# Self attention with scores as (x G) x^T, G = Wq Wk^T made on the chip, in place of separate Q and K projections

## The diff under test

G = Wq Wk^T is made once, in front of batch 0: both weights are transposed on TensorE from the raw loads through the four banks that later hold scores and outputs, split into hi and lo, multiplied, and G is split as well. In each batch A = x G takes the place of Q and K, and the scores are A times x^T with the hi and lo parts of x that are already there. Since x is now read by the scores, the split of the next batch's x (GpSimd's rounding, VectorE's subtraction) waits for the scores; on VectorE it stands between the first and the second query bank. GpSimd's root moves between the two experts of a batch. In batch 0, V comes ahead of A.

```diff
-        w_hi = m.sb("w_hi", [128, NW, KD, 512], F32R)
-        w_lo = m.sb("w_lo", [128, NW, KD, 512], F32R)
+        w_hi = m.sb("w_hi", [128, 4, KD, 512], F32R)
+        w_lo = m.sb("w_lo", [128, 4, KD, 512], F32R)
...
-        qk_hi = m.sb("qk_hi", [128, 2, KD, S], F32R)
-        qk_lo = m.sb("qk_lo", [128, 2, KD, S], F32R)
+        a_hi = m.sb("a_hi", [128, KD, S], F32R)
+        a_lo = m.sb("a_lo", [128, KD, S], F32R)
...
+        def av_bank(n):
+            return ring[n]
+        def next_bank(n):
+            return ring[(0, 1, 2, 3, 1, 2)[n]]
+        def av_jobs(b):
+            a, v = [("a", 0), ("a", 1)], [("v", 0), ("v", 1)]
+            return v + a if isinstance(b, int) and b == 0 else a + v
+        def a_last(b):
+            return av_job(b) + (3 if isinstance(b, int) and b == 0 else 1)
+        GROUPS = 3 * KD
+        def g_place(n):
+            return (WQT, WKT, G)[n // KD], n % KD
...
                 if n >= 3:
-                    sp.wait_ge(w_lo_done, n - 2)
+                    sp.wait_ge(g_full, (n - 2) * KD)
                 sp.dma_start(w_raw[:, n % 3], w_dram[n].rearrange("(t p) n -> p t n", p=128))\
...
             def split_x(b):
                 if not is_int(b, 0):
-                    pool.wait_ge(ring_full, qkv_job(b - 1) + 6)
+                    pool.wait_ge(scores_ready, b)
                 pool.wait_ge(xT_loaded, (b + 1) * 16)
                 own_instruction(pool, waits_alone)
...
+            def body(b):
+                if not is_int(b, B - 1):
+                    split_x(b + 1)
                 for i in range(E // B):
-                    e = b * (E // B) + i
                     for half in range(2):
-                        split_expert(e, half, not (is_int(b, B - 1) and i == E // B - 1))
-
+                        split_expert(b * (E // B) + i, half, not (is_int(b, B - 1) and i == E // B - 1))
+                    if i == 0:
+                        root(b)
+            make_identity(pool, ident[:], ident_done)
...
+            def group_hi(n):
+                slot, t = g_place(n)
+                act.wait_ge(g_full, n + 1)
+                act.copy(w_hi[:, slot, t, :], g_bank[n % KD][:, :]).then_inc(g_hi_done, 1)
...
+            for n in range(2 * KD):
+                group_hi(n)
+            weight_hi(2, WV)
+            for n in range(2 * KD, GROUPS):
+                group_hi(n)
+            av_hi(0, "v")
+            weight_hi(3, WXQ)
+            av_hi(0, "a")
+            weight_hi(4, WXQ + 1)
...
+            def group_lo(n):
+                slot, t = g_place(n)
+                dve.wait_ge(g_hi_done, n + 1)
+                dve.tensor_tensor(w_lo[:, slot, t, :], g_bank[n % KD][:, :], as_f32(w_hi[:, slot, t, :]), ALU.subtract)\
+                    .then_inc(g_out, 1)
...
                 if not is_int(b, 0):
-                    queries(b - 1, range(3))
+                    queries(b - 1, range(1))
+                if not is_int(b, B - 1):
+                    split_x(b + 1)
+                if not is_int(b, 0):
+                    queries(b - 1, range(1, 3))
...
                                       ALU.subtract, ALU.mult).then_inc(x1_ready, 1)
                 if not is_int(b, B - 1):
-                    qkv_lo(b + 1)
-                if not is_int(b, B - 2, B - 1):
-                    split_x(b + 2)
+                    av_lo(b + 1)
...
+            split_x(0)
+            for n in range(2 * KD):
+                group_lo(n)
+            weight_lo(2, WV, 1)
+            for n in range(2 * KD, GROUPS):
+                group_lo(n)
+            av_lo(0, "v")
+            weight_lo(3, WXQ, 2)
+            av_lo(0, "a")
+            weight_lo(4, WXQ + 1, 3)
...
-            def qkv(b):
+            def open_group(n):
+                if n >= KD:
+                    pe.wait_ge(g_out, n - KD + 1)
+            def weight_transposed(n):
+                open_group(n)
+                for t in range(KD):
+                    last = pe.transpose(g_bank[n % KD][:, t * 128:(t + 1) * 128],
+                                        w_raw[:, n // KD, t, (n % KD) * 128:(n % KD + 1) * 128], ident[:])
+                last.then_inc(g_full, 1)
+            def weight_product(n):
+                open_group(n)
+                cols = slice((n % KD) * 128, (n % KD + 1) * 128)
+                for t in range(KD):
+                    last = matmul3(pe, g_bank[n % KD][:, :], w_hi[:, WQT, t, cols], w_lo[:, WQT, t, cols],
+                                   w_hi[:, WKT, t, :], w_lo[:, WKT, t, :], t == 0, t == KD - 1)
+                last.then_inc(g_full, 1)
+            def av(b):
                 pe.wait_ge(xT_lo_done, b + 1)
-                for n in range(4):
-                    open_bank(qkv_job(b) + n)
-                    if is_int(b, 0):
-                        pe.wait_ge(w_lo_done, n // 2 + 1)
-                    bank = bank_of(qkv_job, b, n)
-                    for f in range(2):
-                        cols = slice((2 * (n % 2) + f) * 128, (2 * (n % 2) + f + 1) * 128)
+                for n, (kind, i) in enumerate(av_jobs(b)):
+                    open_bank(av_job(b) + n)
+                    bank = av_bank(n)
+                    if kind == "a":
+                        if is_int(b, 0):
+                            pe.wait_ge(g_out, GROUPS)
+                        for f in range(2):
+                            cols = slice((2 * i + f) * 128, (2 * i + f + 1) * 128)
+                            for t in range(KD):
+                                last = matmul3(pe, bank[:, f * S:(f + 1) * S], w_hi[:, G, t, cols], w_lo[:, G, t, cols],
+                                               xT_hi[:, t, :], xT_lo[:, t, :], t == 0, t == KD - 1)
+                    else:
+                        if is_int(b, 0):
+                            pe.wait_ge(w_lo_done, 1)
                         for t in range(KD):
-                            last = matmul3(pe, bank[:, f * S:(f + 1) * S], w_hi[:, n // 2, t, cols],
-                                           w_lo[:, n // 2, t, cols], xT_hi[:, t, :], xT_lo[:, t, :],
-                                           t == 0, t == KD - 1)
-                    last.then_inc(ring_full, 1)
-                for j in range(2):
-                    open_bank(qkv_job(b) + 4 + j)
-                    if is_int(b, 0):
-                        pe.wait_ge(w_lo_done, 3)
-                    for t in range(KD):
-                        last = matmul3(pe, bank_of(qkv_job, b, 4 + j)[0:QT, :],
-                                       xT_hi[:, t, j * QT:(j + 1) * QT], xT_lo[:, t, j * QT:(j + 1) * QT],
-                                       w_hi[:, 2, t, :], w_lo[:, 2, t, :], t == 0, t == KD - 1)
+                            last = matmul3(pe, bank[0:QT, :],
+                                           xT_hi[:, t, i * QT:(i + 1) * QT], xT_lo[:, t, i * QT:(i + 1) * QT],
+                                           w_hi[:, WV, t, :], w_lo[:, WV, t, :], t == 0, t == KD - 1)
                     last.then_inc(ring_full, 1)
...
-                pe.wait_ge(ring_out, ring_done(qkv_job(b) + 3))
+                pe.wait_ge(ring_out, ring_done(a_last(b)))
                 if not is_int(b, 0):
                     pe.wait_ge(exp_done, b * 2)
                 for j in range(2):
                     for t in range(KD):
                         last = matmul3(pe, s_bank[0:QT, j * S:(j + 1) * S],
-                                       qk_hi[:, 0, t, j * QT:(j + 1) * QT], qk_lo[:, 0, t, j * QT:(j + 1) * QT],
-                                       qk_hi[:, 1, t, :], qk_lo[:, 1, t, :], t == 0, t == KD - 1)
+                                       a_hi[:, t, j * QT:(j + 1) * QT], a_lo[:, t, j * QT:(j + 1) * QT],
+                                       xT_hi[:, t, :], xT_lo[:, t, :], t == 0, t == KD - 1)
                 last.then_inc(scores_ready, 1)
...
-                    qkv(b + 1)
-
-            qkv(0)
+                    av(b + 1)
+            pe.wait_ge(ident_done, 2)
+            for w in range(2):
+                pe.wait_ge(w_loaded[w], 16)
+                for n in range(w * KD, (w + 1) * KD):
+                    weight_transposed(n)
+            pe.wait_ge(g_out, 2 * KD)
+            for n in range(2 * KD, GROUPS):
+                weight_product(n)
+            av(0)
             batches(pe, body)
...
```

More of the change, by code:

```diff
@@ L169, in self_attention @@
     NW = 5
+    G, WV, WXQ = 0, 1, 2
+    WQT, WKT = 2, 3
     with ExitStack() as stack:
@@ L202, in self_attention @@
         o_bank = [m.bank(f"o{n}") for n in range(2)]
+        g_bank = [s_bank, pT_bank, *o_bank]
         ident_done = m.sem("ident_done")
@@ L206, in self_attention @@
         w_hi_done, w_lo_done = m.sem("w_hi_done"), m.sem("w_lo_done")
+        g_full, g_hi_done, g_out = m.sem("g_full"), m.sem("g_hi_done"), m.sem("g_out")
         xT_loaded, xT_hi_done, xT_lo_done = m.sem("xT_loaded"), m.sem("xT_hi_done"), m.sem("xT_lo_done")
@@ L219, in self_attention, with av_job @@
```

(140 more changed lines are left out.)

## What the kernel has to compute

```
def attn(X, W_Q, W_K, W_V):                    # X (8, 224, 512), W_* (512, 512)
    Q = einsum('bnd,de->bne', X, W_Q)
    K = einsum('bnd,de->bne', X, W_K)
    V = einsum('bnd,de->bne', X, W_V)
    A = softmax(einsum('bne,bme->bnm', Q, K) / sqrt(512), axis=-1)
    return einsum('bnm,bme->bne', A, V)
x = layernorm(x + attn(x, W_Q, W_K, W_V))      # then: cross attention, experts
```

## The kernel as it stood

| what | value |
|---|---|
| time, median of three runs | 2623.76 us (2620.3 to 2623.86) |
| time of the profiled execution | 2624.68 us, span 2623.2 us |
| TensorE busy, whole program | 2298.5 us (88%), 13671 matmuls |
| VectorE / ScalarE / GpSimd busy | 1436.1 us (55%) / 1064.6 us (41%) / 864.1 us (33%) |
| last store of the first stage issued | 313.53 us |

### Profiler output for the unedited kernel

The page is one execution under the profiler, slowest core; times in us unless marked ns, Lnnn a source line. Parts: engine busy times, 40 slices in busy tenths (PEclk is TensorE's granted clock), DMA queues, the critical chain, the costliest instruction groups (busy, mean ns, idle before and its releaser), DMA issues. The chain is left out here.

```text
span 2623.2 us, 41027 instructions
## 1 busy us (share of the span) xinstructions
PE 2298.5 (88%) x13671; PEld 2065.2 (79%) x13671; DVE 1436.1 (55%) x2760; ACT 1064.6 (41%) x2017; POOL 864.1 (33%) x861
## 2 busy tenths in 40 slices
PE   6999679999999999949999999999996937878870
PEld 5998669889889889848998998998985726666650
DVE  4444337457457457454564564564565855545546
ACT  2111126346346346332453453453452106666651
POOL 3666414134134134131441441441421313333320
PEclk9999889999999999969999999999998959999985
DMA  6777531121121121031201201201105336656327
GB/s 238 252 243 237 199 126 27 42 68 26 42 68 26 42 68 26 8 111 58 69 13 55 68 14 54 68 14 54 33 1 159 105 122 215 240 175 220 105 100 224
DMA packets 138979, 263.13 MB, mean 100 GB/s; under 512 B 16020, under 2 KB 85764, under 8 KB 136740
## 3 DMA queue, kind: packets, MB, share of 16 engines
q1 hardware_dynamic: 118452, 189.05, 22.9%
q0 software_dynamic: 20192, 72.89, 8.0%
q10 hardware_dynamic: 272, 0.39, 0.0%
HBM read 273.17 MB, written 70.91 MB: 131 GB/s over the span
## 5 line engine op out<-in xcount | busy, mean ns | idle before, releaser
L869 POOL TENSOR_SCALAR xa_probs<-xa_probs,xa_stat 112x752 f32<-112x752 f32 x256 | 228.3, 895 | 1038.2 <-DVE xa_stat L1083 1038.2
L89 PE MATMUL xa_ring<-xa_ctx_hi,xa_wk_hi 128*128 128x376 f32 x1024 | 345.1, 337 | 58.9 <-POOL xa_ctx_lo L857 49.8
L90 PE MATMUL xa_ring<-xa_ctx_lo,xa_wk_hi 128*128 128x376 f32 x1024 | 343.8, 336 | 0.0
L91 PE MATMUL xa_ring<-xa_ctx_hi,xa_wk_lo 128*128 128x376 f32 x1024 | 343.6, 336 | 0.0
L952 ACT ACTIVATE xa_probs<-xa_scores,xa_stat 112x752 f32<-112x752 f32 x256 | 227.6, 889 | 210.6 <-DVE xa_stat L1073 203.1
L89 PE MATMUL xa_ring<-xa_wv_hi,xa_ctx_hi 128*128 128x512 f32 (+1 forms) x768 | 303.7, 395 | 4.4 <-DVEq L719 3.4
L91 PE MATMUL xa_ring<-xa_wv_hi,xa_ctx_lo 128*128 128x512 f32 (+1 forms) x768 | 302.5, 394 | 0.0
L90 PE MATMUL xa_ring<-xa_wv_lo,xa_ctx_hi 128*128 128x512 f32 (+1 forms) x768 | 302.3, 394 | 0.0
L1042 DVE TENSOR_TENSOR xa_v<-xa_ring,xa_v 128x512 fp32r<-128x512 f32 x96 | 66.4, 692 | 415.3 <-ACT xa_v L927 402.2
L927 ACT CAST xa_v<-xa_ring 128x512 fp32r<-128x512 f32 x96 | 56.3, 586 | 459.0 <-PE xa_ring L91 369.8
L89 PEld LDWEIGHTS xa_ring<-xa_ctx_hi,xa_wk_hi 128*128 128x128 f32 x1024 | 194.0, 189 | 60.8 <-issue 50.2
(11 more groups left out here) (273 smaller groups left out, 5276.6 us busy)
## 6 DMA issues: line engine op xcount, KB each, us to landing
ex_w<-w_split_scratch SPq DMA_DIRECT2D x43, 2048.0 KB
ex_w_raw<-in_L_ffn_W_dram SPq DMA_DIRECT2D x43, 1024.0 KB
w_split_scratch<-sa_e_split POOLq DMA_DIRECT2D x32, 1024.0 KB, 5.5
xa_raw<-in_ctxT_dram SPq DMA_DIRECT2D x56, 376.0 KB, 4.9
xa_raw<-in_ctxT_dram SPq DMA_DIRECT2D x56, 374.0 KB, 4.5
sa_e_raw<-in_L_ffn_W_dram POOLq DMA_DIRECT2D x32, 512.0 KB, 6.9
xa_q_raw<-qT_scratch SPq DMA_DIRECT2D x32, 448.0 KB, 5.7
qT_scratch<-sa_xq SPq DMA_DIRECT2D x8, 896.0 KB, 5.3
```

The costliest lines, as they stand in the source:

```text
L89: pe.matmul(out, stat_hi, mov_hi, start=first, stop=False)
L90: pe.matmul(out, stat_hi, mov_lo, start=False, stop=False)
L91: return pe.matmul(out, stat_lo, mov_hi, start=False, stop=last)
L869: pool.tensor_scalar(probs[:, h % 2, j, 0:KW], probs[:, h % 2, j, 0:KW], stat[:, h, j, 3:4], 1.0, ALU.mult, ALU.mult).then_inc(probs_ready, 1)
```

## A guess before measuring

The prediction took TensorE to set the pace in the first stage's batches. Fewer products (-38 us), closed gaps (-5) and a dearer prologue (+9.5) were summed to -33 us, giving 2591 us, range 2580 to 2606.

## Measured

Change in run time: -1.3%.

The changed kernel takes 2586.27 us (median of 4 runs, 2584.96 to 2590.47) against 2622.03 us of the kernel before (4 runs): ratio 0.9867, 95% interval 0.985 to 0.9884. The forecast was 2591 us, 2580 to 2606. The profiled execution took 2585.91 us, span 2584.4 us against 2623.2.

A forecast was written before the change was run, and what follows sets the result against it.

The forecast's parts named there:

- The main cause: First-stage batches: TensorE sets the pace; 48 products fewer save 5.4 us a batch, 38 us in seven batches.
- The closed waits: First-stage batches: VectorE's split of x moves out of the x1 split's way; five gaps give some 5 us.
- five gaps of 1.05 us: TensorE's idle time in batch windows where a further x is split; closing five gives some 5 us.
- The price of the prologue: Before batch 0's scores: making G delays them from 36.45 to near 46 us, 9.5 us later.
- The term that was mis-sized: Prologue, G: 48 products of 512 columns, 0.256 us each, 12.3 us, plus about 2.3 us for slow pitch.
- products at the slow pitch: Prologue: some 5 us of G's products run at the slow pitch, 0.213 us, costing about 2.3 us more.
- The row used for the price: Profile row for TensorE: 24 products of 224 columns take 2.68 us, 0.112 us each at full clock.
- the other terms: Prologue after G: V of batch 0 6 us, x G 5.4, its split 1.2, scores 2.7.
- the start of G: Prologue: G's products start after Wk arrives at 11.55 us and about 5 us of transposes and splits.
- the transposes and splits: Prologue: both weights transposed and split through four banks, about 5 us after Wk is there.
- The rival: First-stage batches: GpSimd or the DMA holds the batch at 34.3 us, giving 2633 us; slower 0.04.
- the other half of the rival: DMA engines hold the batch: traffic squeezed into about 28.5 us asks near 300 GB/s; slower, either half, 0.04.

## Looking back

### Why the prediction was right

**The main cause was forecast.** TensorE sets the pace of a batch, so 48 products less per batch come off the time nearly whole: that was forecast at 5.4 us a batch, 38 us in seven. When the changed kernel made these products twice it took 2629.18 us, 1.0011 times the kernel before (0.9998 to 1.0025), and a batch grew from 28.28 to 33.45 us with TensorE busy in all of it. The saving is thus 5.16 us a batch and 35.8 us in the seven batches behind the prologue (31.0 in the last six intervals, 4.8 in the first), three quarters of all that was gained. Closed waits gave the rest of the gain, and the prologue and the end of the stage took some back; the stage ends 38.9 us earlier.

**The closed waits were forecast at 5 us and are up to 11.5.** VectorE's split of the next x stood in front of the split of x1, for which TensorE's queries wait; the forecast took five gaps of 1.05 us from a window with idle time. With the products put back, the last six intervals take 200.7 us and the kernel before 207.7: 7 us for six gaps. Missed was the first interval, batch 0 to batch 1: there GpSimd came to the root of the first batch only after all four pieces of its experts, VectorE sat 9.5 us before x1 and TensorE 2.5 us before V. The kernel before with the two moves alone (the root between the experts, VectorE's split of x behind that of x1) no longer has this wait, and the interval is 2.6 us shorter (33.41 to 30.80 us). In the changed kernel with all products in it the interval is 4.5 us shorter (28.92 us). Of the other 1.9 us, 1.3 are a shorter wait of TensorE for the softmax (3.9 to 2.6 us), and the rest was not followed up. By time the moves alone gave 2622.83 us against 2628.28, 0.9983 (0.9972 to 0.9995).

**The price of the prologue was oversized: 9.5 us forecast, 6.6 measured.** (The forecast's terms add up to 46.45 us, so to 10.0 us.) The term that was mis-sized is G: 12.3 us at full clock plus 2.3 us for products at the slow pitch (about twice as far apart), 14.6 us. G took 11.0 us, 0.227 us a product. The row used for the price was of 224 columns, 0.112 us; scaled by columns it gives 0.256 us, too much: 512 columns are 2.29 times as many and cost 2.0 times as much. And there was no slow stretch: G's products came at the fast pitch from the second on, behind transposes that had begun at 8.37 us. That the transposes are the reason was not tested, and the slow stretch is not gone for good: in the run that held GpSimd back in the last batch, whose prologue is the same, Wk's transposes began 2.1 us later, G's first group ran at a granted clock of 0.64, G took 12.6 us, and batch 0's scores came at 46.76 us, where the forecast had put them. With the root back behind both experts they came at 41.96 us. So the 6.6 us are those of one trace. Of the other terms, the start of G was right (16.36 us, forecast 16.55) by two errors that cancel: Wk was there 1.0 us later, and the transposes and splits took 3.9 us behind it and not 5. V of batch 0, x G and its split came within half a microsecond each; the scores took 3.3 us where 2.7 was forecast.

**A cost was not seen: 1.7 us at the end of the stage.** With the root between the experts GpSimd goes straight on to the next expert while VectorE writes the last x1: 3.9 us for two writes that took 1.0. In the batches before, this is hidden; behind the last one nothing hides it. With GpSimd held until x1 was written the writes took 1.0 us again and TensorE's wait fell from 7.5 to 4.7 us. From the last scores to the end of the stage the kernel before takes 40.62 us, the changed kernel 42.36, the moves without G 42.88, and the changed kernel with the root back behind both experts 40.73: the cost comes and goes with the place of the root.

**The sum.** Forecast: -38 - 5 + 9.5 = -33.5, written as -33 us. Measured at the end of the stage: -35.8 - 11.5 + 6.6 + 1.7 = -39.0, read straight from the two traces -38.9. The matmuls are 2 us smaller, the waits 6.5 larger, the prologue 3 cheaper, the end 1.7 dearer than forecast. These errors add up to 13 us and in part cancel, so that the time (2586.27 us, forecast 2591) came out within 5 us is partly luck; the main term is not.

**The rival was real, but for one move.** The forecast named GpSimd as the way to the other side: if its work held the batch at 34.3 us, the time would be 2633 us. In the changed kernel GpSimd's work fits, 22 of 28.3 us, and TensorE does not wait for it. With the root back behind both experts the kernel took 2654.76 us, 1.0106 times the kernel before (1.0086 to 1.0126): the batches last 38 us, and TensorE waits 7 us in each for the lo part of x G, which VectorE reaches only behind x1. The forecast read the sum of GpSimd's work and not the place of the root in it; the second is worth 63 to 66 us here, more than the whole gain. The DMA engines, the other half of the rival, did not hold the batch: their share went from 0.74 to 0.87 and TensorE had no wait in six batches; with the products made twice it fell back to 0.74.

### What to carry to other kernels

Where one engine is busy through a whole stage, work taken from it comes off nearly one to one (here 5.16 us a batch where 5.4 was reckoned), and the check is to put the work back and read the period of a batch; the whole time can come out even by chance, as it did here. A shorter period leaves every other engine's order as it was, so look for each small step that stands behind a long block on a side engine and feeds the critical one, and move it ahead before counting on the gain. Such a step can stop the critical engine at another place than the one that it feeds: here the root feeds x1, but TensorE stopped inside V, since VectorE empties the banks of x G only behind x1.

### What the runs showed that was not expected

VectorE is held up by GpSimd during these writes. Instructions of line 474 in the kernel before, duration in ns (least, median, greatest):

```profile
L474 DVE TENSOR_SCALAR sa_x<-sa_res,sa_mv,sa_rs x16: 541/544/548, 58.3 to 295.4; 112x512 f32<-112x512 f32 x16
```

The same in the last batch of the changed kernel:

```profile
L509 DVE TENSOR_SCALAR sa_x<-sa_res,sa_mv,sa_rs x2: 1371/1987/2603, 254.4 to 255.7; 112x512 f32<-112x512 f32 x2
```

The first write ends at 255.73 us, 0.28 us after GpSimd's rounding (254.41 + 1.04 = 255.45), the second at 258.26, 0.29 us after GpSimd's subtraction (255.63 + 2.34 = 257.97). VectorE's time is GpSimd's instruction and a remainder, and GpSimd's own two instructions are among its shortest of their kind (2.34 us is the least of 32). The Trainium skill, in "SBUF — State Buffer", section "Who interferes with whom", says that a VectorE instruction such as tensor_scalar in a mode that uses both ports wants a pair of ports that it shares with GpSimd, and that the one that comes second is blocked for the other's whole instruction. The trace agrees on the blocking: 0.54 us alone, 1.37 and 2.60 us beside the two instructions of GpSimd. Which of the two came first it does not settle: the record of VectorE's first write starts 0.05 us before that of GpSimd's rounding, and in which mode the writes ran no run here shows.

The same seems to have cost the kernel before its long wait for the softmax in batch 0. VectorE's small step on the scores took 1.65 us and ended at 38.74 us, just behind GpSimd's subtraction (35.77 + 2.95 = 38.72); in the changed kernel it took 0.25 us. The step in the kernel before, GpSimd's subtraction beside it, and the step in the changed kernel:

```profile
37.09 1.65 DVE L447 TENSOR_SCALAR sa_stat<-sa_stat 112x2 f32<-112x2 f32 x1
```

```profile
35.77 2.95 POOL L309 TENSOR_TENSOR sa_e_split<-sa_e_raw,sa_e_split 128x1024 fp32r<-128x1024 f32 x1 [0.18 <-POOL sa_e_split L76]
```

```profile
43.71 0.25 DVE L478 TENSOR_SCALAR sa_stat<-sa_stat 112x2 f32<-112x2 f32 x1
```

TensorE waited 3.9 us for the probabilities there and 2.6 us in the changed kernel. No run changed this alone.

A shorter wait did not give its length back: with GpSimd held until the last x1 was written, 2.9 us less waiting made the end of the stage 1.4 us shorter, since about 30 of the query products behind it started at the slow pitch of 0.213 us and not 15.
